# Three edits to a three-layer CIN kernel: the order of TensorE's passes in a mixed group, the place of a 32-row subtraction, and the place of layer 1's relu in ScalarE's row

## The chip, the cores and the metric

One core of one Trainium2 chip runs the whole program. The metric is the device time of one execution in microseconds, as the median of three runs. The kernel before takes 562.68 us (562.10 to 562.74).

## What is computed

A compressed interaction network with three layers runs over x of shape (512, 39, 16): batch, fields, and a dimension d that every layer treats by itself. In each layer the products of every field of x with every row of h go through a weight matrix to 128 outputs, then bias and relu. The first 64 outputs of layers 0 and 1 are the next h; the other 64, and all 128 of layer 2, are summed over d into the result of shape (512, 256).

```python
def _cin(x, Ws, bs):
    F0 = x.shape[1]
    h = x
    outs = []
    n = len(Ws)
    for i, (W, b) in enumerate(zip(Ws, bs)):
        L = W.shape[-1]
        Fk = h.shape[1]
        Wr = W.reshape(F0, Fk, L)
        z = jnp.einsum('bfd,bgd->bfgd', x, h)
        cur = jax.nn.relu(jnp.einsum('bfgd,fgl->bld', z, Wr) + b[None, :, None])
        if i != n - 1:
            h = cur[:, :L // 2]
            direct = cur[:, L // 2:]
        else:
            direct = cur
        outs.append(direct)
    return jnp.concatenate(outs, axis=1).sum(-1)
```

## The kernel before

The loop runs over d, 16 values, with one iteration a value. Batch (512) is the free axis, and the 128 partitions hold pairs of fields. Layer 0 has 7 tiles of 128 pairs, layers 1 and 2 have 20 each; a tile is 128 x 512 products, contracted by a matmul with a 128 x 128 slice of the weights. Tiles go in groups of two. An iteration is a row of 24 steps, one group each (`STEPS`): steps 0 to 9 are layer 1 of this d, steps 10 to 13 the last four groups of layer 2 of the d before, steps 14 to 17 layer 0 of the d after, steps 18 to 23 the first six groups of layer 2 of this d. `A_LAST`, `B_LAST` and `C_LAST` are steps 9, 13 and 17, the ends of the three accumulations.

A product tile is multiplied in one of two ways. A native tile goes through TensorE in fp32 (`z` with `wn`; two matmul instructions a tile). A split tile is rounded to fp32r by ScalarE (`zh`), the rounded part is subtracted from the product (`zl`), and TensorE does three fp32r passes: `zh` with `wh`, `zh` with `wl`, `zl` with `wh`. `MIX` says which: VV is two split tiles whose subtraction VectorE does, PP two that GpSimd subtracts, PN one for GpSimd and one native (the mixed groups), V1 the 32-row remainder of layer 0, whose subtraction (line 394) writes into `zh` itself. In an iteration there are 5 groups VV, 7 PP, 11 PN and one V1.

Every engine runs its own row of instructions in order and waits on semaphores:

- VectorE: per step the product of x and h (line 384, `make`), into `z`, or into the one PSUM buffer `zv` where it will do the subtraction itself; the subtraction of a VV step (line 397, `split`) comes right after the product of the following step, that of V1 two steps later (line 394). The product of step 18 needs the h that layer 1's relu writes.
- ScalarE: the rounding of each step (line 472, `round_products`), and between the roundings the relus. `LAG` places them: layer 1's relu stands ahead of the rounding of step `A_LAST + LAG[1]` = 16, two writes of h of 64 rows (line 482) and one of `direct` (line 486). In the iterations 0 and 15 it stands ahead of step 18 instead. It waits for TensorE to finish step 9. Layer 0's relu stands at step 22, layer 2's (line 493) at step 20.
- GpSimd: the subtractions of PP and PN steps (line 593), and two sums an iteration (lines 600 and 607).
- TensorE: all passes of each group (line 694), in the order of `WHOLE, HIGH, LOW`: native tile, passes with `zh`, passes with `zl`, each kind with a wait for what it reads.
- SyncE: loads of x, one d ahead.

`z` and `zl` have 12 slots, `zh` those of 8 groups. In iteration 0 layers 1 and 2 run natively from weights staged in `xb`, while the weights are split.

Of the kernel before, what the change touches and what calls it, by code (L numbers as in the profile page):

```python
# [37 lines left out]
RING = 12  # L38
HIGHS = 8

LAG = {0: 5, 1: 7, 2: 7}
Q = P // 4


# [16 lines left out]
STEP = {(layer, g): s for s, (layer, g, _) in enumerate(STEPS)}  # L61
A_LAST, B_LAST, C_LAST = STEP[1, ORDER[-1]], STEP[2, ORDER[-1]], STEP[0, 3]
STEADY = 1
WHOLE, HIGH, LOW = range(3)
assert len(STEPS) % RING == 0 == len(STEPS) % HIGHS


def steps_of(i):

    if not isinstance(i, int):  # L70
        return list(range(len(STEPS)))
    return [s for s, (_, _, off) in enumerate(STEPS) if 0 <= i + off < D]
# [11 lines left out]
def mix(i, s):  # L84

    layer, g, _ = STEPS[s]
    return (0, 0, tiles_of(layer, g)) if from_stage(i, s) else MIX[layer][g]


def tally(counts):  # L90


    total, at = 0, {}
    for i in range(-1, D + 1):
        for s in steps_of(i):
            total += counts(*mix(i, s))
            at[i, s] = total
    each = sum(counts(*MIX[layer][g]) for layer, g, _ in STEPS)

    def after(i, s):  # L100
        if isinstance(i, int):
            return at[i, s]
        return (i - STEADY) * each + at[STEADY, s]
    return after
# [5 lines left out]
rounded_over = tally(lambda v, p, n: int(v + p > 0))  # L110
# [86 lines left out]
def cin_kernel(nc, x3_rows, xr_rows, x_rows, w0a, w0b, w1, w1n, w2, w2n, b, ident_dram, out):  # L197
    with ExitStack() as ctx:
# [6 lines left out]
        def sem(name):  # L205
            return ctx.enter_context(nc.semaphore(name))
# [36 lines left out]
        zh_ready = sem("zh_ready")  # L243
# [110 lines left out]
        def _(dve):  # L354
# [46 lines left out]
            def iteration(i, par):  # L401

                split_after = {}
                for s in steps_of(i):
                    make(i, s, par)
                    if mix(i, s)[0]:
                        split_after[s + (2 if s == C_LAST else 1)] = s
                    if s in split_after:
                        split(i, split_after.pop(s))
                for s in split_after.values():  # L410
                    split(i, s)
# [40 lines left out]
        def _(act):  # L452
# [36 lines left out]
            def relu_last(i):  # L489

                act.wait_ge(group_used, groups_over(i, B_LAST))
                act.wait_ge(added2, i)
                act.activation(direct2[:], acc[2][:], ACT.Relu, bias=bias[:, 2:3]).then_inc(acc_read[2], 1)
# [8 lines left out]
            def iteration(i):  # L502

                number = isinstance(i, int)
                for s in steps_of(i):
                    if s == (STEP[2, 0] if number and i in (0, D - 1) else A_LAST + LAG[1]):
                        relu_out(1, i, None if number and i < 1 else groups_over(i, B_LAST),
                                 groups_over(i, A_LAST), direct01[H:L, :])
                    if s == B_LAST + LAG[2] and not (number and (i < 1 or i == D - 1)):
                        relu_last(i)  # L510
                    if s == C_LAST + LAG[0] and not (number and i > D - 2):
                        relu_out(0, i, groups_over(i, A_LAST), groups_over(i, C_LAST), direct01[0:H, :])
# [42 lines left out]
        def _(pool):  # L555
# [40 lines left out]
            def add_last(i):  # L596

                pool.wait_ge(acc_read[2], i)
                pool.wait_ge(added2, i)
                pool.tensor_tensor(sum2[:], sum2[:], direct2[:], ALU.add).then_inc(added2, 1)  # L600
# [8 lines left out]
            def iteration(i):  # L609
                number = isinstance(i, int)  # L610
                for s in steps_of(i):
                    split_products(i, s)
                    if s == 1 and not (number and i < 1):
                        add_first(i - 1)
                    if s == B_LAST + LAG[2] + 1 and not (number and (i < 1 or i == D - 1)):
                        add_last(i)
# [22 lines left out]
        @block.tensor  # L639
        def _(pe):  # L640
            def group(i, s):
                layer, g, off = STEPS[s]
                v, p, _ = mix(i, s)
                slot, n = slot_of(i, s), tiles_of(layer, g)
                number = isinstance(i, int)
                into = acc[0] if layer == 2 and number and i + off == D - 1 else acc[layer]
                first, last = g == 0, s in (A_LAST, B_LAST, C_LAST)
                if first:

                    before_it = i + 1 if layer == 0 else i  # L650
                    if into is not acc[layer]:
                        pe.wait_ge(acc_read[0], D)
                    elif not (number and before_it < 1):
                        pe.wait_ge(acc_read[layer], before_it)
                if from_stage(i, s):

                    if layer == 0:
                        pe.wait_ge(w0_folded, 1 if g == 0 else 2)
                    elif layer == 1:
                        pe.wait_ge(w1_in[GROUP * g >= W1_HALVES[1][0]], 16)  # L660
                    else:
                        pe.wait_ge(w2_in, 16 * len(W2_HALVES))
                elif number and i == 0 and layer == 0:
                    pe.wait_ge(w_split[0], W_PARTS[0])
                    pe.wait_ge(w0_native, sum(ly == 0 for ly, _ in NATIVE))

                parts = []
                for k in [*range(v + p, n), *range(v + p)]:
                    t = GROUP * g + k
                    if from_stage(i, s):  # L670
                        d = Q if (layer, t) == (0, 6) else H if layer and t == HALF else P
                        parts += [(WHOLE, stage[0:d, stage_at(layer, t), :], z[0:d, slot, k, :])]
                    elif k >= v + p:
                        parts += [(WHOLE, wn[:, NATIVE[layer, t], :], z[:, slot, k, :])]
                    elif s == C_LAST:
                        parts += [(LOW, wh[:, SPLIT[layer, t], :], zh[:, zh_at(i, s) + k, :])]
                    else:
                        at = SPLIT[layer, t]
                        hi, lo = zh[:, zh_at(i, s) + k, :], zl[:, slot, k, :]
                        parts += [(HIGH, wh[:, at, :], hi), (LOW, wh[:, at, :], lo)]  # L680
                        if not (layer and t == HALF):
                            parts += [(HIGH, wl[:, at, :], hi)]
                parts.sort(key=lambda part: part[0])
                for m, (kind, w, zz) in enumerate(parts):
                    if m == 0 or kind != parts[m - 1][0]:
                        if kind == WHOLE:
                            pe.wait_ge(z_made, groups_over(i, s))
                        elif kind == HIGH:
                            pe.wait_ge(zh_ready, rounded_over(i, s))
                        elif v:  # L690
                            pe.wait_ge(vect_split, vect_over(i, s))
                        else:
                            pe.wait_ge(pool_split, pool_over(i, s))
                    mm = pe.matmul(into[:], w, zz, start=first and m == 0, stop=last and m == len(parts) - 1)  # L694
                mm.then_inc(group_used, 1)

            def iteration(i):
                for s in steps_of(i):
                    group(i, s)

            def stay_busy(count):

                for _ in range(count):
                    pe.matmul(acc[2][:], direct2[:, 0:L], direct2[:], start=True, stop=True)

            pe.wait_ge(blank_ready, 1)
            stay_busy(5)
            iteration(-1)
            stay_busy(3)
            iteration(0)  # L710
            pe.wait_ge(w_split[1], W_PARTS[1])
            pe.wait_ge(w_split[2], W_PARTS[2])
            pe.wait_ge(wn_in, 16 * 2)
            with pe.Fori(0, (D - 4) // 2) as pair:
                iteration(2 * pair + 1)
                iteration(2 * pair + 2)
            iteration(D - 3)
            iteration(D - 2)
            iteration(D - 1)
            iteration(D)  # L720

            pe.wait_ge(ident_in, 16)
            pe.wait_ge(added01, D + 1)
            for k in range(B // P):
                mm = pe.transpose(acc[1][:, k * L:(k + 1) * L], sum01[:, k * P:(k + 1) * P], ident[:])
            mm.then_inc(turned, 1)
            for n in range(2):
                pe.wait_ge(added2, D + 1 + n)
                for k in range(half_rows):
                    at = (half_rows * n + k) * P  # L730
                    mm = pe.transpose(turned2[n][:, k * L:(k + 1) * L], sum2[:, at:at + P], ident[:])  # L731
                mm.then_inc(turned, 1)
# [47 lines left out]
```

## Time and profile before

| | |
|---|---|
| median of 3 runs | 562.68 us (562.10 to 562.74) |
| profiled execution, its time | 562.94 us |
| its span in the trace | 561.1 us |
| TensorE busy | 554.2 us, 99% of the span |
| VectorE busy | 534.9 us, 95% |
| GpSimd busy | 514.8 us, 92% |
| ScalarE busy | 389.7 us, 69% |

Times in the trace count from the span's start; 1.8 us of the execution lie outside the span. Busy is the union of an engine's instructions. Ends of matmuls are modelled, and a matmul's record runs on into the next one's, so starts are what counts there. Two instructions of VectorE that follow one another directly overlap by about 0.08 us in the records.

### The profile page before, as it was taken

What the parts mean: (1) busy time and instruction counts of PE and PEld (TensorE: products, weight loads), DVE (VectorE), ACT (ScalarE), POOL (GpSimd) and SP (SyncE); (2) the same over time, 40 slices, a digit from 0 to 9 for tenths busy, and PEclk for the clock granted to TensorE, in tenths of its full rate; (3) what the DMA queues carried; (4) which work ended last, traced back from release to release, by engine and by line L of the source; (5) the groups of instructions that cost most, each with busy time, mean ns of one, the idle gap of its engine ahead of it and who ended that gap; (6) DMA issues with size and microseconds to landing.
All of it is one profiled execution on the core that took longest, in us unless ns stands there. A gap on an engine that the chain in (4) does not pass through costs nothing.

```text
span 561.1 us, 7890 instructions
## 1 busy us (share of the span) xinstructions
PE 554.2 (99%) x2013; PEld 377.5 (67%) x2013; DVE 534.9 (95%) x484; ACT 389.7 (69%) x517; POOL 514.8 (92%) x336
## 2 busy tenths in 40 slices
PE   8989999999999999999999999999999999999997
PEld 3445676766767767677677677776676766767665
DVE  4679999999999999999999999999999999999985
ACT  2354686967769686786967769586786967768553
POOL 2287999999999999999999999999999999999995
PEclk9999999999999999999999999999999999999999
DMA  8994992936729185491927639194581927630001
GB/s 334 423 413 178 425 418 98 355 152 238 285 86 371 65 322 201 179 344 47 364 113 267 257 109 375 40 349 175 204 319 72 369 84 285 220 127 23 2 1 37
DMA packets 21103, 122.41 MB, mean 218 GB/s; under 512 B 2400, under 2 KB 3552, under 8 KB 8928
## 3 DMA queue, kind: packets, MB, share of 16 engines
q1 hardware_dynamic: 21088, 122.24, 57.3%
q8 instruction: 6, 0.10, 0.1%
q14 instruction: 9, 0.07, 0.0%
HBM read 121.70 MB, written 0.52 MB: 218 GB/s over the span
## 4 chain that ended last, share of the span: by engine, by line
PE 92%; DMA 5%; DVE 1%; issue 1%; ACT 0%; SPq 0%; DVEq 0%; ACTq 0%
PE acc L694 92%; DMA xr<-in_xr_rows 5%; DVE z L384 1%; ACT zh L472 0%; DVE zv L384 0%; DVE zh L394 0%; DVE sum L444 0%; PE acc L731 0%; SPq L315 0%; SPq L314 0%; SPq L313 0%; PE h_in L731 0%; SPq L273 0%; ACT xr L551 0%; DVEq L380 0%
## 5 line engine op out<-in xcount | busy, mean ns | idle before, releaser
L593 POOL TENSOR_TENSOR zl<-z,zh 128x512 fp32r<-128x512 f32 (+1 forms) x273 | 460.8, 1724 | 17.8 <-ACT zh L472 16.5
L384 DVE TENSOR_TENSOR z<-xb,h_in 128x1024 f32<-128x1024 f32 x259 | 304.8, 1214 | 11.4 <-issue 5.0
L472 ACT ACTIVATE zh<-z 128x512 fp32r<-128x512 f32 (+1 forms) x273 | 214.6, 796 | 105.1 <-DVE z L384 90.8
L694 PE MATMUL acc<-zh,wh 128*128 128x512 f32 x546 | 280.4, 518 | 1.5 <-DVE zh L394 1.5
L694 PE MATMUL acc<-zh,wl 128*128 128x512 f32 x500 | 196.5, 393 | 0.0
L694 PE MATMUL acc<-zl,wh 128*128 128x512 f32 x531 | 179.5, 394 | 0.0
L694 PE MATMUL acc<-z,wn 128*128 128x512 f32 x334 | 170.3, 591 | 0.0
L694 PEld LDWEIGHTS acc<-zh,wh 128*128 128x128 f32 x546 | 102.6, 188 | 58.8 <-issue 25.7
L694 PEld LDWEIGHTS acc<-zh,wl 128*128 128x128 f32 x500 | 94.0, 188 | 55.1 <-issue 40.6
L694 PEld LDWEIGHTS acc<-zl,wh 128*128 128x128 f32 x531 | 99.4, 188 | 24.0 <-POOL zl L593 0.6
L472 ACT ACTIVATE zh<-zv 128x1024 fp32r<-128x1024 f32 (+1 forms) x91 | 87.2, 958 | 35.2 <-DVE zv L384 32.9
L397 DVE TENSOR_TENSOR zl<-zv,zh 128x1024 fp32r<-128x1024 f32 x76 | 93.0, 1223 | 0.4
L384 DVE TENSOR_TENSOR zv<-xb,h_in 128x1024 f32<-128x1024 f32 x61 | 74.7, 1224 | 0.6
L694 PEld LDWEIGHTS acc<-z,wn 128*128 128x128 f32 x334 | 62.7, 188 | 14.2
L384 DVE TENSOR_TENSOR z<-xr,x3p 128x1024 f32<-128x1024 f32 (+1 forms) x34 | 40.6, 1198 | 3.9 <-DMA xr<-in_xr_rows 3.8
L482 ACT ACTIVATE h_in<-acc,bias 64x512 f32<-64x512 f32 x62 | 40.3, 650 | 4.2 <-PE acc L694 3.0
L694 PE MATMUL acc<-z,xb 128*128 128x512 f32 (+2 forms) x78 | 35.1, 600 | 0.6 <-DVE xb L420 0.3
L580 POOL TENSOR_TENSOR wl<-xb,wh 128x128 fp32r<-128x128 f32 (+1 forms) x23 | 12.5, 578 | 21.6 <-ACT wh L460 21.4
L384 DVE TENSOR_TENSOR zv<-xr,x3p 128x1024 f32<-128x1024 f32 (+1 forms) x30 | 28.7, 956 | 0.1
L694 PEld LDWEIGHTS acc<-z,xb 128*128 128x128 f32 (+2 forms) x78 | 14.2, 189 | 20.9 <-issue 19.7
L486 ACT ACTIVATE direct<-acc,bias 64x512 f32<-64x512 f32 x30 | 20.6, 685 | 0.8
L607 POOL TENSOR_TENSOR sum<-sum,direct 128x512 f32<-128x512 f32 x15 | 19.5, 1301 | 0.0
(36 smaller groups left out, 85.1 us busy)
## 6 DMA issues: line engine op xcount, KB each, us to landing
xb<-in_x_rows SPq DMA_DIRECT2D x80, 1024.0 KB, 5.2
xr<-in_xr_rows SPq DMA_DIRECT2D x15, 1024.0 KB, 5.2
xr<-in_xr_rows SPq DMA_DIRECT2D x16, 768.0 KB, 4.4
x<-in_x_rows SPq DMA_DIRECT2D x16, 256.0 KB, 3.6
xb<-in_w SPq DMA_DIRECT2D x2, 768.0 KB, 12.1
xr<-in_xr_rows SPq DMA_DIRECT2D x2, 512.0 KB, 5.2
xb<-in_w SPq DMA_DIRECT2D x2, 512.0 KB, 10.2
xb<-in_w0a SPq DMA_DIRECT2D x1, 448.0 KB, 5.0
```

The costliest lines, as they stand in the source:

```text
L384: dve.tensor_tensor(to, xs[0:rw, t0:t0 + n, :], h[layer][0:rw, :].unsqueeze(1).to_broadcast([rw, n, B]), ALU.mult).then_inc(z_made, 1)
L397: dve.tensor_tensor(zl[0:rw, slot, :, :], zv[0:rw, :, :], zh[0:rw, zh_at(i, s):zh_at(i, s) + 2, :].bitcast(F32), ALU.subtract).then_inc(ve ...
L472: act.activation(zh[0:rw, zh_at(i, s):zh_at(i, s) + k, :], src, ACT.Copy).then_inc(zh_ready, 1)
L482: act.activation(h[layer + 1][half * H:(half + 1) * H, :], acc[layer][0:H, :], ACT.Relu, bias=bias[0:H, layer:layer + 1]).then_inc(h_ready ...
L486: act.activation(direct, acc[layer][H:L, :], ACT.Relu, bias=bias[H:L, layer:layer + 1]).then_inc(acc_read[layer], 1)
L580: pool.tensor_tensor(wl[:, at:at + many, :], stage[:, s0:s0 + many, :], wh[:, at:at + many, :].bitcast(F32), ALU.subtract).then_inc(w_spli ...
L593: pool.tensor_tensor(zl[0:rw, slot, 0:p, :], z[0:rw, slot, 0:p, :], hi.bitcast(F32), ALU.subtract).then_inc(pool_split, 1)
L607: pool.tensor_tensor(sum01[:], sum01[:], direct01[:], ALU.add).then_inc(added01, 1)
L694: mm = pe.matmul(into[:], w, zz, start=first and m == 0, stop=last and m == len(parts) - 1)
```

## The change

Within a mixed group the passes with `zh` now come first, then the native tile (which no longer waits for the product by itself, since the rounded one comes later than it), then the pass with `zl`. In iteration 0 VectorE does the 32-row subtraction of step 17 right after that step's product, not two steps later. `LAG[1]` goes from 7 to 5: layer 1's relu stands ahead of the rounding of step 14, not of step 16, in the iterations 1 to 14.

```diff
-LAG = {0: 5, 1: 7, 2: 7}
+LAG = {0: 5, 1: 5, 2: 7}
...
-WHOLE, HIGH, LOW = range(3)
+HIGH, WHOLE, LOW = range(3)
...
                     if mix(i, s)[0]:
-                        split_after[s + (2 if s == C_LAST else 1)] = s
+                        split_after[s + (1 if s != C_LAST else 0 if isinstance(i, int) and i < 1 else 2)] = s
...
                     if m == 0 or kind != parts[m - 1][0]:
-                        if kind == WHOLE:
+                        if kind == HIGH:
+                            pe.wait_ge(zh_ready, rounded_over(i, s))
+                        elif kind == WHOLE and m == 0:
                             pe.wait_ge(z_made, groups_over(i, s))
-                        elif kind == HIGH:
-                            pe.wait_ge(zh_ready, rounded_over(i, s))
+                        elif kind == WHOLE:
+                            pass
                         elif v:
                             pe.wait_ge(vect_split, vect_over(i, s))
```

ScalarE's row in the loop over d, around steps 14 to 16 (`zh<-zv 128x1024` is the rounding of step 14, a VV step, `zh<-z 128x512` that of step 15, `zh<-z 128x1024` that of step 16; `h_in` and `direct` are layer 1's relu):

```order
-L472 ACTIVATE zh<-zv 128x1024
-L472 ACTIVATE zh<-z 128x512
 L478 REGISTER_ALU
 L482 ACTIVATE h_in<-acc,bias 64x512 x2
 L486 ACTIVATE direct<-acc,bias 64x512
 L470 REGISTER_ALU
+L472 ACTIVATE zh<-zv 128x1024
+L470 REGISTER_ALU
+L472 ACTIVATE zh<-z 128x512
+L470 REGISTER_ALU
```

The three instructions of the relu now stand ahead of the rounding of step 14, of which VectorE's next subtraction takes its input.

VectorE's row in iteration 0, steps 16 to 23 (`zv 128x512` is the product of step 17):

```order
 L384 TENSOR_TENSOR z<-xr,x3p 128x1024
 L384 TENSOR_TENSOR zv<-xr,x3p 128x512
-L384 TENSOR_TENSOR z<-xb,h_in 128x1024 x2
-L394 TENSOR_TENSOR zh<-zv,zh 32x512
-L384 TENSOR_TENSOR z<-xb,h_in 128x1024 x4
+L394 TENSOR_TENSOR zh<-zv,zh 32x512
+L384 TENSOR_TENSOR z<-xb,h_in 128x1024 x6
```

The 32-row subtraction now stands ahead of the products of steps 18 and 19.

## Rows read from the trace of the kernel before

**Rows 1.** The page's first part: busy time, share of the span and instructions.

```profile
PE 554.2 (99%) x2013; PEld 377.5 (67%) x2013; DVE 534.9 (95%) x484; ACT 389.7 (69%) x517; POOL 514.8 (92%) x336
```

**Rows 2.** Window of 120 us in the loop over d: busy us of each engine, clock, DMA.

```profile
core 0: us, PE busy (x) PEld busy (x) DVE busy (x) ACT busy (x) POOL busy (x), PEclk, DMA share, GB/s
80.00:200.00 120.00, 120.00 (x453) 84.71 (x452) 119.71 (x108) 87.24 (x112) 118.00 (x73) 1.00 0.57 215
```

**Rows 3.** Timeline of VectorE, once an iteration: start us, us, instruction.

```profile
240.71 0.68 DVE L394 TENSOR_TENSOR zh<-zv,zh 32x512 fp32r<-32x512 f32 x1
...
274.21 0.68 DVE L394 TENSOR_TENSOR zh<-zv,zh 32x512 fp32r<-32x512 f32 x1
```

**Rows 4.** Timeline of ScalarE, steps 12 to 17 of one iteration.

```profile
265.63 1.76 ACT L472 ACTIVATE zh<-z 128x1024 fp32r<-128x1024 f32 x2 [1.70 <-DVE z L384]
267.90 1.03 ACT L472 ACTIVATE zh<-zv 128x1024 fp32r<-128x1024 f32 x1 [0.51 <-DVE zv L384]
...
269.68 1.33 ACT L482 ACTIVATE h_in<-acc,bias 64x512 f32<-64x512 f32 x2
...
271.74 1.06 ACT L472 ACTIVATE zh<-z 128x1024 fp32r<-128x1024 f32 x1
```

**Rows 5.** Timeline of VectorE, steps 14 and 15 of that iteration.

```profile
266.64 1.22 DVE L384 TENSOR_TENSOR zv<-xr,x3p 128x1024 f32<-128x1024 f32 x1
267.77 1.21 DVE L384 TENSOR_TENSOR z<-xr,x3p 128x1024 f32<-128x1024 f32 x1
268.96 1.23 DVE L397 TENSOR_TENSOR zl<-zv,zh 128x1024 fp32r<-128x1024 f32 x1
```

**Rows 6.** Timeline of TensorE, the last pass of step 9 there.

```profile
267.68 0.39 PE L694 MATMUL acc<-zl,wh 128*128 128x512 f32 x1
```

**Rows 7.** Timeline of GpSimd and TensorE, step 2: subtraction, first pass that reads it.

```profile
254.12 2.39 POOL L593 TENSOR_TENSOR zl<-z,zh 128x1024 fp32r<-128x1024 f32 x1
...
257.28 0.40 PE L694 MATMUL acc<-zl,wh 128*128 128x512 f32 x1
```

**Rows 8.** Timeline of TensorE and VectorE, iteration 0, steps 16 to 20.

```profile
39.72 0.61 PE L694 MATMUL acc<-zl,wh 128*128 128x512 f32 x2
41.86 0.47 PE L694 MATMUL acc<-zh,wh 128*128 128x512 f32 x1 [1.52 <-DVE zh L394]
...
38.64 2.35 DVE L384 TENSOR_TENSOR z<-xb,h_in 128x1024 f32<-128x1024 f32 x2 [2.85 <-issue]
41.03 0.68 DVE L394 TENSOR_TENSOR zh<-zv,zh 32x512 fp32r<-32x512 f32 x1
41.74 1.22 DVE L384 TENSOR_TENSOR z<-xb,h_in 128x1024 f32<-128x1024 f32 x1
```

**Rows 9.** Timeline of ScalarE, iteration 0, the rounding of step 17.

```profile
36.24 0.58 ACT L472 ACTIVATE zh<-zv 128x512 fp32r<-128x512 f32 x1
```

**Rows 10.** Timeline of TensorE and ScalarE, a mixed group (step 1) and its rounding.

```profile
249.60 0.64 ACT L472 ACTIVATE zh<-z 128x512 fp32r<-128x512 f32 x1
...
254.80 1.02 PE L694 MATMUL acc<-z,wn 128*128 128x512 f32 x2
...
255.89 0.40 PE L694 MATMUL acc<-zh,wl 128*128 128x512 f32 x1
```

**Rows 11.** Timeline of GpSimd and TensorE, step 2 of iteration 15.

```profile
522.53 2.41 POOL L593 TENSOR_TENSOR zl<-z,zh 128x1024 fp32r<-128x1024 f32 x1
...
525.23 0.40 PE L694 MATMUL acc<-zl,wh 128*128 128x512 f32 x1
```

**Rows 12.** Timeline of VectorE, iteration 15, the products of steps 18 and 19.

```profile
537.63 2.35 DVE L384 TENSOR_TENSOR z<-xb,h_in 128x1024 f32<-128x1024 f32 x2 [2.17 <-issue]
```

**Rows 13.** Timeline of VectorE and TensorE, step 0: subtraction, passes that read it.

```profile
249.54 1.22 DVE L397 TENSOR_TENSOR zl<-zv,zh 128x1024 fp32r<-128x1024 f32 x1
...
254.33 0.63 PE L694 MATMUL acc<-zl,wh 128*128 128x512 f32 x2
```

**Rows 14.** Timeline of TensorE, its first ten matmuls.

```profile
1.30 6.67 PE L704 MATMUL acc<-direct 128*128 128x512 f32 x10 [1.30 <-POOL direct L618]
```

## The prediction

> **What bounds the kernel now.** I read the page's shares first, then the busy time by windows, then the timelines of four engines at the places that the edits touch. The shares name TensorE, 99% busy, but VectorE stands at 95% and GpSimd at 92% [rows 1]. The windows say more: inside the loop over d TensorE is busy all of 120 us, VectorE 119.7, GpSimd 118.0 [rows 2]. So two engines are full at once. An iteration takes 33.50 us on VectorE's row, from one 32-row subtraction to the next [rows 3], and TensorE, which never stops, keeps the same pace. The small rest that VectorE has free is no reserve: it sits in its few waits for a rounding. ScalarE is the one with room, 87 of 120 us [rows 2]. A kernel in this state gains only where every full engine gains, and it loses where any of them does. What matters is therefore what each edit does to VectorE's row.
>
> **The relu of layer 1, two steps sooner.** It is a move on ScalarE only: three instructions of 2.06 us in all, from the first h write at 269.68 to the rounding behind it at 271.74 [rows 4]. Nothing is added. The question is who stands behind them. Before, it was the rounding of step 16, a PP step, whose reader is GpSimd. Now it is the rounding of step 14, a VV step. VectorE makes that product from 266.64 on, makes the product of step 15 from 267.77, and then at once subtracts at 268.96 [rows 5]. ScalarE's rounding runs from 267.90 to 268.93 [rows 4] and so fits exactly into the one product between. VectorE's subtraction starts 0.03 us after it, so any delay of this rounding is a delay of VectorE, one for one.
>
> How long a delay: the rounding of step 13 ends at 265.63 + 1.76 = 267.39 [rows 4]. The relu starts 0.03 later, at 267.42, takes 2.06, and the rounding of step 14 then ends at 267.42 + 2.06 + 1.03 = 270.51. The subtraction starts at 270.54 where it stood at 268.96: **1.58 us**. That is the lower value. The upper one comes from the relu's own wait, the last pass of step 9, which starts at 267.68 and ends at 268.07 [rows 6]. If TensorE kept that place, the relu would start at 268.10 and the subtraction would be late by 2.26 us. I take 1.58, because TensorE does not keep its place. It now stands behind its inputs by a fixed distance; when VectorE is late, TensorE closes up until it waits for a subtraction. The nearest such place that I see is step 2: GpSimd ends at 254.12 + 2.39 = 256.51 and TensorE reads at 257.28, a reserve of 0.77 us [rows 7]. With TensorE 0.77 closer, step 9 ends at 267.30, ahead of 267.42, and the relu's wait costs nothing.
>
> Can VectorE win the 1.58 back in the same iteration? Only in idle time behind it, and it has 0.3 us in 120 [rows 2]. h for step 18 comes sooner than before, but VectorE did not wait for it: the window leaves no room for such a wait. The rounding of step 15 comes 1.5 us late too, but it serves GpSimd, in a step that is not the tight one, and the next product is late by as much. So each of the 14 iterations with the new place (1 to 14) takes 33.50 + 1.58 = 35.08 us: **+22.1 us** on VectorE.
>
> **The 32-row subtraction at once in iteration 0.** TensorE waits for it: its last passes of step 16 start at 39.72 and 39.95, the pass of step 17 could start at 40.17 and starts at 41.86, because VectorE has the subtraction behind the products of steps 18 and 19 [rows 8]. Its input is there at 36.24 + 0.58 = 36.82 [rows 9], and VectorE stands idle until 38.64 [rows 8]. Put there, its 0.68 us are free, ending at about 37.5. TensorE gains 1.7 us at this place. VectorE gains less: its product of step 20 starts at 38.64 + 2 x 1.13 = 40.90 instead of 41.74, 0.83 us sooner. Since VectorE is the limit after that, the 1.7 shrinks to **-0.83 us** at the end; the rest becomes TensorE standing closer to its inputs. Its cover is the 2.85 us wait for h; if that went, the 0.68 would be back on VectorE's row.
>
> **The order in a mixed group.** The native tile takes 0.86 us on TensorE: from its start at 254.80 to the second pass behind it at 255.89 are 1.09, less 0.23 for the pass between [rows 10]. The number of passes and of changes between fp32 and fp32r stays. The passes with zh come 0.86 sooner and have room: the rounding ends at 249.60 + 0.64 = 250.24, 4.5 us ahead of the group [rows 10]. The pass with zl comes 0.86 later, which gives PN steps more reserve. But the tight place is a PP step [rows 7], and there the order does not change. The bounds are 11 groups an iteration by the 0.01 us that starts of passes differ, 0.1 us either way, on an engine that will have 1.6 us free: **0**.
>
> **The end.** TensorE still has a reserve when the last iterations come, and the delay eats it first: at step 2 of iteration 15 GpSimd ends at 524.94, TensorE reads at 525.23, so 0.29 us [rows 11]. Behind step 9 of iteration 15 the chain runs through TensorE: its end, then the relu, then VectorE at 537.63, after 2.17 us without work [rows 12]. There VectorE follows TensorE, so nothing more is absorbed and nothing is added.
>
> **Sum:** 22.1 - 0.83 - 0.29 = +21.0 us. The profiled execution took 562.94 us (561.1 of span and 1.8 around it), so 583.9; the median of the runs is 0.26 lower, so **583.7 us**.
>
> **Rivals.**
> - *Not slower: VectorE's stall is swallowed.* VectorE's zl of a VV step is there at 250.76 and read at 254.33, 3.6 us later [rows 13]. If VectorE's row had slack enough, at least 1.58 us an iteration, the stall would sit in front of that reserve and never reach TensorE. Then only the first edit's gain is left: between 0.8 and 1.7 us, 561 to 562. It decides from a free time of 1.58 us in 33.50 on VectorE, and the window shows under 0.1. Against it also: the delay repeats 14 times, and a reserve is spent once.
> - *The relu's own wait governs.* If TensorE does not close up, each iteration costs 2.26, 14 x 2.26 = 31.6, less 1.1: 593.2. It needs TensorE to hold its distance behind VectorE while VectorE falls back, which speaks against it; a partial form (0.2 us an iteration) gives 587.
> - *A smaller stall.* If the relu's three instructions take less than 2.06 us in their new place, or the rounding behind them starts before they end, the stall could be 1.3 to 1.45: 580 to 582. Inside the range.
> - *The clock.* TensorE will stand idle for about 1.6 us in 35, spread over several waits. The granted clock is 1.00 in the window [rows 2], and a wait of 1.5 us in iteration 0 [rows 8] leaves nothing behind that shows later. The first ten matmuls took 6.67 us [rows 14], where ten at 0.43 us (half of the native tile's 0.86) would take 4.3, a loss of 2.4 us. If such a loss came once in each of the 14 iterations, 1.6 of it would fall into the idle time and 0.8 x 14 = 11 us would be added: 595. The Trainium skill, page "TensorE: Matmul & The Clock Gate", section "What's actually happening", says of the clock that "the default state is throttled, and activity releases the throttle". By that rule a TensorE that gets idle time stands nearer to the 1.2 GHz level than now; by the rows of this kernel waits of this size leave the clock where it is.
>
> **How the numbers follow.** The forecast with its neighbours (stall 1.4 to 1.85 us) has 0.86, the swallowed stall 0.06, the relu's wait in full 0.05, the clock 0.01, and 0.02 is left for a stall under 1.4. The range goes from 580 (14 x 1.3) to 588 (14 x 1.9): about 0.87 lies inside. A measurement can tell 0.2%, 1.1 us, from no change. Faster by more than that needs the swallowed stall and the larger part of TensorE's 1.7 us: 0.03. Within it: 0.03. Slower: 0.94.
>
> **What would show it.** In the profile of the changed kernel: the 32-row subtraction every 35.1 us instead of 33.5; VectorE idle 1.6 us ahead of the subtraction behind step 15, released by the rounding, some 22 us in total over 14 times; the first h write of layer 1's relu right behind the rounding of step 13; TensorE with waits of some tenths for GpSimd's subtraction ahead of the zl passes of PP steps, 20 us or more in all; in iteration 0 the pass of step 17 right behind step 16. Wrong would be: a VectorE that shows no such wait, a wait of 2.2 us there, or TensorE busy all the time at a longer period.

## The result and the profile after

The changed kernel takes **584.0 us** (median of 5 runs, 583.53 to 585.29), the kernel before 562.5 on the same chips: a ratio of 1.0386 (95% interval 1.0372 to 1.0400). Forecast were 583.7 us and a range of 580 to 588. The profiled execution has a span of 582.3 us, 21.2 more than before.

The page's shares, then the window of 120 us that [rows 2] show of before:

```profile
PE 569.1 (98%) x2013; PEld 371.7 (64%) x2013; DVE 535.1 (92%) x484; ACT 386.9 (66%) x517; POOL 515.7 (89%) x336
```

```profile
80.00:200.00 120.00, 118.19 (x433) 79.44 (x432) 115.07 (x104) 83.88 (x108) 113.24 (x70) 1.00 0.55 202
```

No engine has more to do than in [rows 1] (VectorE 535.1 us busy against 534.9, GpSimd 515.7 against 514.8), and none is full any more. VectorE is busy 115.07 of 120 us instead of 119.71, and so is everything behind it less. TensorE's busy time is larger (569.1 against 554.2) for the same 2013 matmuls, because a matmul's record runs on into the next one's (0.39 us recorded, 0.23 from start to start) and so covers short waits; it hides idle time, and the starts are what to go by. The granted clock is 1.00 as before.

Who waited for whom, longest in total (us, times, longest):

```profile
PEld acc L696 <- POOL zl L593: 48.6, 132, 0.9
...
DVE zl L397 <- ACT zh L472: 22.2, 14, 1.9
...
PE acc L696 <- POOL zl L593: 8.1, 27, 0.5
```

The middle line is the new wait: VectorE ahead of its subtraction, for ScalarE's rounding, 14 times, once for each iteration with the relu's new place, 22.2 us in all. The other two are its echo in TensorE's weight loads (PEld) and matmuls (PE), which stand behind GpSimd's subtractions. The wait that [rows 8] show in iteration 0, 1.52 us of TensorE for line 394, is gone.

One iteration on ScalarE, steps 12 to 15, and on VectorE, steps 14 to 16, the places of [rows 4, 5]:

```profile
274.20 1.76 ACT L472 ACTIVATE zh<-z 128x1024 fp32r<-128x1024 f32 x2 [1.69 <-DVE z L384]
275.99 0.65 ACT L482 ACTIVATE h_in<-acc,bias 64x512 f32<-64x512 f32 x1
...
277.34 0.68 ACT L486 ACTIVATE direct<-acc,bias 64x512 f32<-64x512 f32 x1
278.04 1.03 ACT L472 ACTIVATE zh<-zv 128x1024 fp32r<-128x1024 f32 x1
```

```profile
275.21 1.22 DVE L384 TENSOR_TENSOR zv<-xr,x3p 128x1024 f32<-128x1024 f32 x1
276.34 1.22 DVE L384 TENSOR_TENSOR z<-xr,x3p 128x1024 f32<-128x1024 f32 x1
279.10 1.23 DVE L397 TENSOR_TENSOR zl<-zv,zh 128x1024 fp32r<-128x1024 f32 x1 [1.54 <-ACT zh L472]
```

The relu starts at 275.99, 0.03 behind the rounding of step 13 (274.20 + 1.76), and so waits for nothing itself. The rounding of step 14 ends at 279.07, and VectorE subtracts at 279.10. From the product of step 15 to the subtraction are 2.76 us where [rows 5] have 1.19: 1.57 more. The 32-row subtraction comes once in 35.06 us instead of 33.50:

```profile
249.29 0.69 DVE L394 TENSOR_TENSOR zh<-zv,zh 32x512 fp32r<-32x512 f32 x1
...
284.35 0.68 DVE L394 TENSOR_TENSOR zh<-zv,zh 32x512 fp32r<-32x512 f32 x1
```

Iteration 0, VectorE and TensorE, the place of [rows 8]:

```profile
36.46 0.68 DVE L394 TENSOR_TENSOR zh<-zv,zh 32x512 fp32r<-32x512 f32 x1 [1.06 <-ACT zh L472]
38.25 4.62 DVE L384 TENSOR_TENSOR z<-xb,h_in 128x1024 f32<-128x1024 f32 x4 [1.11 <-ACT h_in L482]
```

```profile
39.84 0.62 PE L696 MATMUL acc<-zl,wh 128*128 128x512 f32 x2
40.30 0.40 PE L696 MATMUL acc<-zh,wh 128*128 128x512 f32 x1
```

The subtraction lies in VectorE's idle time, 36.46 to 37.14, the products of steps 18 to 21 follow one another from 38.25, and the pass of step 17 starts at 40.30, right behind step 16.

### The profile page after: what moved, and what is told of

It is laid out like the page before. It is cut to its first block and busy times, and to the rows that moved or that the text cites. A ratio compares the mean times of both kernels' runs of the same rounds, so it can differ in the third digit from the quotient of the medians.

```text
span 582.3 us, 7782 instructions
## 1 busy us (share of the span) xinstructions
PE 569.1 (98%) x2013; PEld 371.7 (64%) x2013; DVE 535.1 (92%) x484; ACT 386.9 (66%) x517; POOL 515.7 (89%) x336
## 5 line engine op out<-in xcount | busy, mean ns | idle before, releaser
L696 PE MATMUL acc<-zl,wh 128*128 128x512 f32 x531 | 253.1, 532 | 8.3 <-POOL zl L593 8.1
L696 PE MATMUL acc<-zh,wh 128*128 128x512 f32 x546 | 213.9, 396 | 0.0
L696 PEld LDWEIGHTS acc<-zl,wh 128*128 128x128 f32 x531 | 94.2, 188 | 83.5 <-POOL zl L593 48.6
L397 DVE TENSOR_TENSOR zl<-zv,zh 128x1024 fp32r<-128x1024 f32 x76 | 93.0, 1224 | 22.6 <-ACT zh L472 22.2
```

Source lines behind the costliest of these rows:

```text
L397: dve.tensor_tensor(zl[0:rw, slot, :, :], zv[0:rw, :, :], zh[0:rw, zh_at(i, s):zh_at(i, s) + 2, :].bitcast(F32), ALU.subtract).then_inc(ve ...
```

## The experiments

All medians are beside runs of the kernel before on the same chip (562.4 to 562.5); ratios with their 95% intervals. Four kernels take the three edits apart, four move what stands between the relu and VectorE, one asks what is left.

### The relu alone

```diff
-LAG = {0: 5, 1: 7, 2: 7}
+LAG = {0: 5, 1: 5, 2: 7}
```

> The kernel before with one edit: layer 1's relu ahead of step 14's rounding (in iterations 1 to 14). Theory (the relu delays the rounding that VectorE's next subtraction reads, 1.57 us in each of 14 iterations, and the other two edits give back under 1 us): 584.8 us, the changed kernel's 584.0 plus the 0.8 of the 32-row subtraction; period 35.06 us; VectorE's wait for the rounding 14 times, 22 us in all. Rival (the new order of passes carries part of the loss, because TensorE reads the rounded part sooner): clearly below 584, with a shorter period.

Measured: 585.06 us (1.0397, 1.0383 to 1.0410), span 583.4. VectorE's row of groups:

```profile
L397 DVE TENSOR_TENSOR zl<-zv,zh 128x1024 fp32r<-128x1024 f32 x76 | 93.0, 1224 | 23.0 <-ACT zh L472 22.6
```

The whole loss and a little more is in this one number. The little more is 1.06 us: 0.8 of the subtraction that is missing here, and something in iteration 1. The timeline of ScalarE, TensorE (the last pass of step 9) and VectorE there:

```profile
66.76 1.33 ACT L482 ACTIVATE h_in<-acc,bias 64x512 f32<-64x512 f32 x2 [0.82 <-PE acc L694]
```

```profile
66.20 0.39 PE L694 MATMUL acc<-zl,wh 128*128 128x512 f32 x1
```

```profile
69.88 1.23 DVE L397 TENSOR_TENSOR zl<-zv,zh 128x1024 fp32r<-128x1024 f32 x1 [2.35 <-ACT zh L472]
```

In iteration 1 the relu itself waits 0.82 us for TensorE's step 9, and VectorE waits 2.35 us, a delay of 2.38. That is the upper value of the prediction (2.26) with one thing more: the relu starts 0.17 us behind the recorded end of step 9's last pass (66.20 + 0.39), where the prediction had 0.03. Later waits are shorter: 22.6 us less 2.35 over the 13 others makes 1.56 each. TensorE has closed up by then, as the prediction says. In the changed kernel the wait of iteration 1 is 1.94 us, since the earlier subtraction has already brought TensorE nearer.

### The order alone

```diff
-WHOLE, HIGH, LOW = range(3)
+HIGH, WHOLE, LOW = range(3)
```

(with the waits as in the change)

> The kernel before with one edit: the fp32 tile between the zh and the zl passes. Theory (the rounding is there 4.5 us ahead, the number of passes stays): 562.5, within 0.5 us; period 33.49. Rival (the order costs or gains at each of 11 mixed groups an iteration, 165 in all, through the change between fp32 and fp32r): over 1 us either way, seen as another distance between the starts of passes around the fp32 tile.

Measured: 562.4 us (0.9999, 0.9991 to 1.0008). A mixed group on TensorE:

```profile
256.11 0.39 PE L696 MATMUL acc<-zh,wl 128*128 128x512 f32 x1
256.35 1.02 PE L696 MATMUL acc<-z,wn 128*128 128x512 f32 x2
256.80 0.80 PE L696 MATMUL acc<-zl,wh 128*128 128x512 f32 x1
257.44 0.40 PE L696 MATMUL acc<-zh,wh 128*128 128x512 f32 x1
```

From the fp32 tile's start to the second pass behind it are 1.09 us, as in [rows 10]: the tile costs 0.86 wherever it stands, and the changes between fp32 and fp32r cost nothing that differs.

### The early subtraction alone, and with the order

```diff
-                        split_after[s + (2 if s == C_LAST else 1)] = s
+                        split_after[s + (1 if s != C_LAST else 0 if isinstance(i, int) and i < 1 else 2)] = s
```

> The kernel before with one edit: the 32-row subtraction of iteration 0 right behind its product. Theory (TensorE gains 1.7 us there, VectorE 0.83; TensorE may keep the 0.83 and what its last reserve of 0.29 gives): -1.1 us, 561.4. Rivals: -1.7 (TensorE alone is the limit, 560.8); 0 (a later wait takes it back, 562.5).

> The changed kernel with layer 1's relu back ahead of step 16. Theory: the order is worth nothing by itself and nothing beside the earlier subtraction, since the tight places are groups without an fp32 tile: 561.4, as with the subtraction alone. Rival (with TensorE closer to its inputs, the 0.86 us that the order gives to the zl pass of mixed groups counts): up to 0.6 us below the subtraction alone.

Measured: 561.83 (0.9992, 0.9976 to 1.0008) for the subtraction alone, 561.76 (0.9985, 0.9976 to 0.9994) with the order. The second interval lies below 1, the first doesn't. 0.7 us below the kernel before is what both medians say, near the 0.83 of VectorE and below the 1.1 expected. The traces say it more sharply, since the work up to the product of step 17 in iteration 0 takes another time in each execution. That product, in the kernel before, with the order alone, with the subtraction alone and with both:

```profile
35.10 0.69 DVE L384 TENSOR_TENSOR zv<-xr,x3p 128x512 f32<-128x512 f32 x1
36.18 0.69 DVE L384 TENSOR_TENSOR zv<-xr,x3p 128x512 f32<-128x512 f32 x1
34.24 0.69 DVE L384 TENSOR_TENSOR zv<-xr,x3p 128x512 f32<-128x512 f32 x1
35.02 0.69 DVE L384 TENSOR_TENSOR zv<-xr,x3p 128x512 f32<-128x512 f32 x1
```

From there to the end of the spans (561.1, 562.2, 559.3, 560.1) it is 526.0, 526.0, 525.1 and 525.1 us. So the early subtraction is worth 0.9 us and the order nothing, by itself or beside it, to about 0.1 us.

TensorE's own gain in iteration 0 is no fixed number. In the kernels that leave the subtraction late, its wait for line 394 is 1.52 us in [rows 8], and with the relu alone and with the order alone:

```profile
41.36 0.47 PE L694 MATMUL acc<-zh,wh 128*128 128x512 f32 x1 [0.82 <-DVE zh L394]
42.93 0.47 PE L696 MATMUL acc<-zh,wh 128*128 128x512 f32 x1 [1.83 <-DVE zh L394]
```

The pair of last passes of step 16 starts 5.30 us behind VectorE's product of step 17 where TensorE waits 0.82, 4.62 us where it waits 1.52 and 4.30 us where it waits 1.83: the closer TensorE comes to VectorE in an execution, the longer it waits. The 1.7 of the prediction was one such value.

### Less of the relu ahead of the rounding

```diff
+            def direct_out(i):
+                act.activation(direct01[H:L, :], acc[1][H:L, :], ACT.Relu,
+                               bias=bias[H:L, 1:2]).then_inc(acc_read[1], 1)
...
+                    if not (number and i == D - 1) and s == (STEP[2, 0] if number and i == 0 else A_LAST + 7):
+                        direct_out(i)
```

(`relu_out` writes only h for layer 1)

> The changed kernel with the third instruction of the relu (direct, 0.71 us with its start) left ahead of step 16; the two h writes stay ahead of step 14. Theory (the loss is what stands ahead of step 14's rounding, instruction by instruction): the wait of VectorE falls by 0.71 from 1.57 to 0.86 us, 14 times, 10 us in all: 574.1 (573 to 575), period 34.35. Rival (the loss comes from the relu's wait for TensorE's step 9, whatever stands behind it): 584.

Measured: 572.61 us (1.0181, 1.0165 to 1.0196), span 570.4. Taking one of the three instructions away from that place halves the loss, which rules out the rival. It is 1.5 us better than expected. The timeline shows why:

```profile
270.72 1.32 ACT L482 ACTIVATE h_in<-acc,bias 64x512 f32<-64x512 f32 x2
271.98 1.01 ACT L472 ACTIVATE zh<-zv 128x1024 fp32r<-128x1024 f32 x1
```

```profile
273.02 1.23 DVE L397 TENSOR_TENSOR zl<-zv,zh 128x1024 fp32r<-128x1024 f32 x1 [0.73 <-ACT zh L472]
```

Behind the second h write the rounding starts 0.06 us before that write ends, where behind `direct` it starts 0.02 after. So VectorE's wait is 0.73, not about 0.83 (the expected 0.86 less the 0.03 that part each recorded wait from its delay).

### VectorE's subtraction one product later

The edit puts the subtraction of step 14 behind the product of step 16 in iterations 1 to 15:

```diff
-                        split_after[s + (1 if s != C_LAST else 0 if isinstance(i, int) and i < 1 else 2)] = s
+                        split_after[s + (0 if s == C_LAST and isinstance(i, int) and i < 1 else 2 if s == C_LAST or (s == STEP[0, 0] and not (isinstance(i, int) and i < 1)) else 1)] = s
```

> The changed kernel with VectorE's subtraction of step 14 behind the product of step 16 instead of 15, in iterations 1 to 15; ScalarE's row is the changed one. Theory (only VectorE's wait for the rounding counts): the rounding has one product more, 1.13 us, to finish; a wait of about 0.45 us is left, 14 x 0.45 = 6.3 less 1: 568 (567 to 570). Rival (the late rounding hurts through GpSimd, ScalarE or the zh slots): near 584, since nothing on those engines changes.

Measured: 569.87 us (1.0128, 1.0113 to 1.0144). ScalarE's row is that of the changed kernel to the instruction, and 14 of the 21.5 us are gone: the late rounding costs by its reader on VectorE. The timeline there:

```profile
272.88 1.23 DVE L397 TENSOR_TENSOR zl<-zv,zh 128x1024 fp32r<-128x1024 f32 x1 [0.42 <-ACT zh L472]
274.14 0.70 DVE L384 TENSOR_TENSOR zv<-xr,x3p 128x512 f32<-128x512 f32 x1
```

The wait is 0.42 as expected, yet the result is 1.9 us above the 568. The product of step 17 goes into the same `zv` that this subtraction reads, so now it has to wait for it: 1.26 us from start to start, where a product that follows a subtraction directly starts 1.14 after it (279.10 to 280.24 in the changed kernel). 0.12 us in each of 14 iterations is 1.7.

### The relu one step sooner, and one step later

```diff
-LAG = {0: 5, 1: 5, 2: 7}
+LAG = {0: 5, 1: 4, 2: 7}
```

(with 6 in place of 4 for the later one; the sooner one also leaves out the relu in the last row of the loop, i = 16, which has a step 13 but no layer 1)

> The changed kernel with layer 1's relu one step sooner still, ahead of step 13's rounding. Theory: now the relu reaches its own wait, for TensorE's step 9, which in the changed kernel ends 6.1 us behind step 9's product; from there 2.06 for the relu, 0.66 and 1.03 for the roundings 13 and 14: VectorE waits about 1.96 us, 14 times, less 1: 589 (587.5 to 590.5). Rival (any place ahead of step 14 costs the same 1.57): 584.

> The changed kernel with layer 1's relu ahead of step 15's rounding, one step later than in the change and one sooner than before. Theory: step 14's rounding is on time again and step 15 is GpSimd's, so VectorE waits nowhere: 561.8, as the order and the subtraction without the relu. Rival (the loss is proportional to how early the relu stands, about half of it for one step): 573.

Sooner: 591.73 us (1.0523, 1.0507 to 1.0539). Later: 561.65 us (0.9982, 0.9973 to 0.9991). One step later the loss is not halved but gone: step 15 is a PN step, whose reader is GpSimd. One step sooner it is larger, by the relu's own wait:

```profile
279.30 1.32 ACT L482 ACTIVATE h_in<-acc,bias 64x512 f32<-64x512 f32 x2 [0.62 <-PE acc L696]
```

```profile
278.31 0.80 PE L696 MATMUL acc<-zl,wh 128*128 128x512 f32 x1
```

```profile
283.07 1.22 DVE L397 TENSOR_TENSOR zl<-zv,zh 128x1024 fp32r<-128x1024 f32 x1 [2.09 <-ACT zh L472]
```

The relu waits 0.62 us for TensorE, VectorE 2.09, or 2.12 of delay. 1.96 was expected. TensorE stands where it did: the record of step 9's last pass, the middle line, ends at 279.11, 0.47 behind the start of VectorE's product of step 14 (278.64), and in the changed kernel at 275.70, 0.49 behind 275.21. (The 6.1 us of the expectation are not the distance from step 9's product, at 268.37 there, which is 7.3.) What had been left out is the hand-over: the relu starts 0.19 us behind that end, as it started 0.17 behind it in iteration 1 of the relu alone, and not 0.03. 14 x 0.16 = 2.2 accounts for most of the 2.7 by which 589 was low.

### What is left for VectorE to give

Order and early subtraction, the relu at step 16, and from iteration 1 on all subtractions two products later:

```diff
-LAG = {0: 5, 1: 5, 2: 7}
+LAG = {0: 5, 1: 7, 2: 7}
...
-                        split_after[s + (1 if s != C_LAST else 0 if isinstance(i, int) and i < 1 else 2)] = s
+                        split_after[s + (2 if not (isinstance(i, int) and i < 1) else 1 if s != C_LAST else 0)] = s
```

> The order and the early subtraction, layer 1's relu ahead of step 16 as before, and from iteration 1 on every VectorE subtraction stands behind the second product after its own, not the first. Theory (VectorE's only waits in the loop are the 0.05 us ahead of each of its four subtractions for the rounding; with them gone VectorE runs faster than TensorE, which then keeps the whole 1.7 us that iteration 0 gains): -1.7 us, 560.8, TensorE's period 33.49, VectorE's subtractions without a wait. Rival (GpSimd's subtractions hold TensorE as closely as VectorE did): as the order and the early subtraction alone, 561.7.

Measured: 560.91 us (0.9976, 0.9967 to 0.9985), 1.5 below the kernel before and faster than both kernels. VectorE's line 394, then its group of subtractions:

```profile
204.98 0.68 DVE L394 TENSOR_TENSOR zh<-zv,zh 32x512 fp32r<-32x512 f32 x1
238.35 0.68 DVE L394 TENSOR_TENSOR zh<-zv,zh 32x512 fp32r<-32x512 f32 x1
```

```profile
L397 DVE TENSOR_TENSOR zl<-zv,zh 128x1024 fp32r<-128x1024 f32 x76 | 92.6, 1218 | 0.0
```

An iteration takes 33.37 us on VectorE's row here, 33.50 in [rows 3], and no subtraction waits. TensorE is busy all of the window from 80 to 200 us, as before, so it is the limit, and VectorE gets ahead of it until iteration 15. There the relu waits for TensorE, and VectorE for the relu:

```profile
534.16 1.32 ACT L482 ACTIVATE h_in<-acc,bias 64x512 f32<-64x512 f32 x2 [1.81 <-PE acc L696]
```

```profile
535.57 2.35 DVE L384 TENSOR_TENSOR z<-xb,h_in 128x1024 f32<-128x1024 f32 x2 [3.95 <-issue]
```

The product of step 17 starts at 34.31 here, and from it to the end of the span (559.0) are 524.7 us: 1.3 less than in the kernel before, not the 1.7 expected, and 0.4 less than with the order and the early subtraction alone. By the medians the difference from the latter (561.76) is 0.9 us, but the two were run on different occasions and their intervals overlap.

## Why the prediction was right

- **Two full engines.** VectorE had no reserve that mattered. A delay of 1.57 us an iteration came out at 1.56 in the period (35.06 against 33.50), so nothing was made up.
- **The size of the delay.** 1.58 us was worked out, 1.57 measured. The reason, the relu ahead of a rounding that VectorE reads next, is shown from three sides: by the relu alone (all of the loss), by taking an instruction away (half of it), and by moving the reader or the relu one place (two thirds of it, all of it).
- **Which of the two values governs.** The lower one, from iteration 2 on. The upper value is real, though, and the prediction left it out of its sum where it applies once: iteration 1, before TensorE has closed up. There the changed kernel waits 1.94 us and not 1.55, 0.4 us in all. The value itself was 0.1 too small, by the hand-over from TensorE to ScalarE (0.17 to 0.19 us against 0.03).
- **The early subtraction, -0.83.** In the changed kernel the products of steps 18 to 21 run without the gap, as forecast. With the relu left alone the medians gave 0.7 and the traces 0.9.
- **The order, 0.** 0.9999 by itself, and the 1.09 us around the fp32 tile unchanged.
- **The end, -0.29.** This term was wrong, in size and in mechanism. The prediction has the chain behind step 9 of iteration 15 run through TensorE, so that TensorE's reserve takes up a part of the delay. The trace shows another releaser. ScalarE in iteration 15, the roundings of steps 12 and 13 and the relu, before and then changed, and VectorE's product of step 18 in the changed kernel:

```profile
534.42 1.76 ACT L472 ACTIVATE zh<-z 128x1024 fp32r<-128x1024 f32 x2 [1.75 <-DVE z L384]
536.21 1.33 ACT L482 ACTIVATE h_in<-acc,bias 64x512 f32<-64x512 f32 x2
```

```profile
555.56 1.76 ACT L472 ACTIVATE zh<-z 128x1024 fp32r<-128x1024 f32 x2 [1.76 <-DVE z L384]
557.35 1.32 ACT L482 ACTIVATE h_in<-acc,bias 64x512 f32<-64x512 f32 x2
```

```profile
558.76 2.35 DVE L384 TENSOR_TENSOR z<-xb,h_in 128x1024 f32<-128x1024 f32 x2 [2.17 <-issue]
```

  The relu starts 0.03 behind the rounding of step 13 in both, though TensorE's record of step 9 ends 0.20 ahead of the relu before (536.01) and 0.34 ahead of it changed (557.01). TensorE coming closer therefore saves nothing. The roundings wait for VectorE, so VectorE's delay comes through in full: from the last 32-row subtraction (509.20 and 530.34) to the product of step 18 (537.63 in [rows 12], 558.76 here) it is 28.4 us in both kernels. The balance agrees. From the product of step 17 in iteration 0 (35.10 and 34.71) to the product of step 18 in iteration 15 it is 502.53 us before and 524.05 changed, 21.52 more; the delays are 13 x 1.57 + 1.97 = 22.38, less 0.83 they are 21.55, and nothing is left for the 0.29. The spans differ by 21.2 only because the changed kernel's profiled execution came to that first product 0.4 us sooner.
- **The clock** stayed at 1.00 in the window while TensorE's weight loads waited 132 times for GpSimd's subtractions, by up to 0.9 us, and its matmuls 27 times, by up to 0.5. That rival is out for this kernel. The Trainium skill, page "TensorE: Matmul & The Clock Gate", section "What's actually happening", ties the clock to activity; no row of this loop shows it fall.

The increase is 21.5 us against the 21.0 of the sum (584.0 against 562.5 beside it): iteration 1 has 0.4 more, the end 0.3 more, and thirteen delays of 1.57 for 1.58 give 0.1 back.

## What to carry to other kernels

Work that moves on an engine with room is free only if nobody on a full engine reads what stands behind it: before such a move, look up for each instruction that gets pushed back who reads it next and how much time lies between (here 1.13 us of one product for a rounding of 1.03). One place further the same 2.06 us cost nothing. A wait inside the moved work has two prices, one while its releaser keeps its distance and one after it has closed up; the first holds for the first iteration and the second for the rest.

## What had not been expected of the hardware

ScalarE's rounding from PSUM starts 0.06 us before the end of an h write of 64 rows but 0.02 after the end of the `direct` write: a difference of 0.08 us, yet with VectorE waiting for it in 14 iterations some 1.1 us in the total. The relu starts 0.17 to 0.19 us behind the recorded (modelled) end of the pass that it waits for. And a subtraction that the next product must wait for, because they share `zv`, costs 0.12 us beyond the subtraction itself.
